# Five stages of a one-core network kernel regrouped: layernorm, the order of the first attention, softmax over heads, gated linear attention

### What does this kernel compute?

```python
x = x + attn_a(layernorm(x))  # 16 heads of 64, RoPE, causal softmax
x = x + ffn(layernorm(x))     # 8 experts mixed by a gate
x = x + attn_b(layernorm(x))  # attention over channels
x = x + ffn(layernorm(x))
x = x + attn_c(layernorm(x))  # scores / sqrt(8), softmax(axis=1): over the 16 heads
x = x + mix(layernorm(x))
x = x + linear(layernorm(x))  # 16 heads of 8, below
x = x + mix(layernorm(x))

# linear: n is its input
x_norm = (n - mu) / sqrt(var + eps) * ln_g + ln_b
q, k, v = split(x_norm @ qkv_w.T + qkv_b)
gate = sigmoid(n @ gate_w.T + gate_b)
gate = gate / (mean(gate, -1) + eps)
q, k = elu(q * gate) + 1, elu(k * gate) + 1
out = (q @ cumsum(k v)) / (q @ cumsum(k) + eps) @ proj_w.T + proj_b   # by head
```

### What does the change do?

The layernorm centres with one matrix (identity less the mean), keeps the result in PSUM, takes the variance as a full matmul, and 1/sqrt as exp(-0.5 ln) over the whole tile. The plan of the first attention places items by step of the pair: preparations of a pair begin at step 25 of the pair before, its 40 maxima go to 31 steps (30 to 38, then 39 to 8 and 9 to 20 of the next), and chunk 2 of the first pair is prepared ahead of the first step. In the softmax over heads GpSimd scales 5 heads and VectorE 11, the partial sums become 4 where 5 were summed, and the matmuls for them go in two halves, the first behind the third fill. The gated projections take their reciprocals by ln and exp on ScalarE, and their loops are interleaved. In the linear attention the scores use four row groups of 32 rows, ScalarE spreads the queries for four tiles at once, GpSimd has no work, and division, projection and addition go along in the loop, which is unrolled.

```diff
...
+                def centre(c):
+                    nc.tensor.matmul(cen[:, c], const["centre"][:], x[:, chunk(c)],
+                                     start=True, stop=True).then_inc(norm.centred, 1)
+                def variance(c):
                     pe.wait_ge(norm.squared, b + c + 1)
...
+                    nc.tensor.matmul(var[:, c], const["mean"][:], sq[:, chunk(c)], start=True,
+                                     stop=True).then_inc(norm.var, 1)
+                centre(0)
+                centre(1)
+                for c in range(NC):
+                    if c + 2 < NC:
+                        centre(c + 2)
+                    variance(c)
...
+                nc.scalar.preload_act_table_set("natural_log_exp_and_others")
                 def square(c):
                     act.wait_ge(norm.centred, b + c + 1)
-                    nc.scalar.activation(sq[:, chunk(c)], cen[:, chunk(c)], ACT.Square).then_inc(norm.squared, 1)
+                    nc.scalar.activation(sq[:, chunk(c)], cen[:, c], ACT.Square).then_inc(norm.squared, 1)
                 def root(c):
                     act.wait_ge(norm.var, b + c + 1)
-                    nc.scalar.activation(std[:, c], var[:, c, 0:4], ACT.Sqrt, bias=const["eps"][:]).then_inc(norm.std, 1)
+                    nc.scalar.activation(log[:, chunk(c)], var[:, c], ACT.Ln, bias=const["eps"][:]).then_inc(norm.logged, 1)
+                    act.wait_ge(norm.logged, b + c + 1)
+                    nc.scalar.activation(rstd[:, chunk(c)], log[:, chunk(c)], ACT.Exp, scale=-0.5).then_inc(norm.rooted, 1)
                 square(0)
...
+                square(1)
+                for c in range(NC):
+                    if c + 2 < NC:
+                        square(c + 2)
+                    root(c)
...
+                for c in range(NC):
+                    dve.wait_ge(norm.rooted, b + c + 1)
+                    nc.vector.tensor_tensor(out[:, chunk(c)], cen[:, c], rstd[:, chunk(c)],
                                             ALU.mult).then_inc(norm.out, 1)
...
+    order = [(c, kt) for c in range(NC) for kt in range(4 * c + 4)]
+    steps = [(p,) + s for p in range(PAIRS) for s in order]
     ahead = {}
...
+    def place(p, k, item):
+        i = len(order) * p + k
+        if 0 <= i < len(steps):
+            ahead.setdefault(steps[i], []).append(item)
+    def spread(p, first, last, items):
+        for i, item in enumerate(items):
+            place(p, first + i * (last + 1 - first) // len(items), item)
+    def prepared(p, c, rope, turned, hi, v):
+        for k, item in zip((rope, turned, hi, hi, v), (("rope", "dve", p, c), ("turned", None, p, c), ("hi", None, p, c),
+                                                       ("lo", None, p, c), ("v", "dve", p, c))):
+            place(p, k, item)
+    full = len(order)
     for p in range(PAIRS):
         if p:
...
+            prepared(p, 0, 25 - full, 27 - full, 28 - full, 30 - full)
+            spread(p, 30 - full, 32 - full, maxima(p, 0))
+            place(p, 34 - full, turn(p, 0))
+            prepared(p, 1, 29 - full, 31 - full, 32 - full, 33 - full)
+            spread(p, 33 - full, 38 - full, maxima(p, 1))
+            place(p, 0, turn(p, 1))
+            prepared(p, 2, 33 - full, 35 - full, 36 - full, 37 - full)
+            prepared(p, 3, 37 - full, 39 - full, 0, 2)
+            spread(p, 39 - full, 8, maxima(p, 2))
+        else:
+            prepared(p, 3, 0, 2, 3, 2)
+            spread(p, 0, 8, maxima(p, 2))
+        place(p, 10, turn(p, 2))
+        spread(p, 9, 20, maxima(p, 3))
+        place(p, 22, turn(p, 3))
+    plan = [item for c in range(3) for _, item in prepare(0, c)]
+    plan += maxima(0, 0) + [turn(0, 0)] + maxima(0, 1) + [turn(0, 1)]
...
-        ADDS = 3
+        ADDS = 4
+        POOL_HEADS = 5
         POOL_QUAD = 2
...
-                    e = ex[:, g % 2, 4 * POOL_QUAD:4 * POOL_QUAD + 4]
-                    nc.gpsimd.tensor_tensor(e, e, rtot[:, None, :].broadcast_to([P, 4, CW]),
+                    e = ex[:, g % 2, 4 * POOL_QUAD:4 * POOL_QUAD + POOL_HEADS]
+                    nc.gpsimd.tensor_tensor(e, e, rtot[:, None, :].broadcast_to([P, POOL_HEADS, CW]),
...
-                    if r == POOL_QUAD:
+                    if r >= POOL_QUAD:
                         pe.wait_ge(pool_scaled, g + 1)
-                    else:
+                    if r != POOL_QUAD:
                         pe.wait_ge(scaled, len(DVE_QUADS) * g + DVE_QUADS.index(r) + 1)
...
+                def sum_half(g, half):
+                    pe.wait_ge(added, ADDS * g + 3 + half)
+                    if g and half == 0:
                         pe.wait_ge(copied, g)
                         pe.wait_ge(scaled, len(DVE_QUADS) * g)
...
+                    for i in (2 * half, 2 * half + 1):
+                        last = nc.tensor.matmul(total[:], const["ident"][:], part[:, i], start=(i == 0), stop=(i == 3))
+                    if half:
+                        last.then_inc(totalled, 1)
...
-                        if j == 1 and g + 1 < GROUPS:
-                            sum_first(g + 1)
+                        if j == 2 and g + 1 < GROUPS:
+                            sum_half(g + 1, 0)
                     if g + 1 < GROUPS:
-                        sum_rest(g + 1)
+                        sum_half(g + 1, 1)
...
-                    nc.vector.tensor_tensor(part[:, 0:3], part[:, 0:3], part[:, 4:7], ALU.add).then_inc(added, 1)
+                    for i in (0, 2):
+                        nc.vector.tensor_tensor(part[:, i:i + 2], part[:, i:i + 2], part[:, i + 4:i + 6],
+                                                ALU.add).then_inc(added, 1)
                 def scale_heads(g):
                     dve.wait_ge(inverted, g + 1)
                     for r in DVE_QUADS:
-                        e = ex[:, g % 2, 4 * r:4 * r + 4]
-                        nc.vector.tensor_tensor(e, e, total[:, None, :].broadcast_to([P, 4, CW]),
+                        first = 4 * POOL_QUAD + POOL_HEADS if r > POOL_QUAD else 4 * r
+                        e = ex[:, g % 2, first:4 * r + 4]
+                        nc.vector.tensor_tensor(e, e, total[:, None, :].broadcast_to([P, 4 * r + 4 - first, CW]),
...
+                nc.scalar.preload_act_table_set("natural_log_exp_and_others")
+                for c in range(NC):
+                    act.wait_ge(mean_ps, c + 1)
+                    nc.scalar.activation(log_mean[:, chunk(c)], ps[:, c], ACT.Ln, bias=const["eps"][:]).then_inc(logged, 1)
+                    act.wait_ge(logged, c + 1)
+                    nc.scalar.activation(rsum[:, chunk(c)], log_mean[:, chunk(c)], ACT.Exp, scale=-1.0).then_inc(inverted, 1)
                 for i, (m, c) in enumerate(items):
+                    act.wait_ge(lin_done, i + 1)
+                    if i >= 2:
+                        act.wait_ge(ex_done, i - 1)
+                    nc.scalar.activation(low[:, m], lin[:, m, chunk(c)], ACT.Relu, scale=-1.0).then_inc(low_done, 1)
                     act.wait_ge(low_done, i + 1)
-                    nc.scalar.activation(ex[:, m, chunk(c)], low[:, m, chunk(c)], ACT.Exp).then_inc(ex_done, 1)
+                    nc.scalar.activation(ex[:, m, chunk(c)], low[:, m], ACT.Exp, scale=-1.0).then_inc(ex_done, 1)
...
+                nc.gpsimd.memset(v_pad[:], 0.0).then_inc(cleared, 1)
                 nc.gpsimd.memset(v_ext[:, :, P:2 * P], 1.0).then_inc(ones_in, 1)
+                pool.wait_ge(cleared, 1)
+                for g in range(4):
+                    pool.wait_ge(v_in, g + 1)
+                    for r in range(4):
+                        src = v_ext[:, 4 * g:4 * g + 4, 0:P].rearrange("p t (j r d) -> p t j r d", j=4, r=4)[:, :, :, r]
+                        nc.gpsimd.tensor_copy(v_pad[:, 4 * g:4 * g + 4, 4 * r:4 * r + 4, HD * r:HD * r + HD],
+                                              src).then_inc(v_padded, 1)
+                pool.wait_ge(ones_in, 1)
+                pool.wait_ge(v_padded, 16)
...
+                for c in range(NC):
+                    gained_by_norm(c)
+                for c in range(NC):
+                    normed_gate(c)
+                    linear(2 * c)
+                    linear(2 * c + 1)
+                    if c == 1:
+                        for g in range(4):
+                            values(g)
+                    if c >= 2:
+                        elu(2 * c - 4)
+                        elu(2 * c - 3)
+                for i in range(4, len(items)):
+                    elu(i)
...
+                def scores(t):
+                    if t % 4 == 0:
+                        pe.wait_ge(spread, t + 4)
+                    if t:
+                        pe.wait_ge(masked, 2 * t)
+                    for j in range(4):
+                        rows = slice(32 * j, 32 * j + 32)
+                        last = nc.tensor.matmul(qk[:, j], k[rows, tile(t)], q_spread[rows, t].rearrange("p r q -> p (r q)"),
```

(128 more changed lines are left out.)

251 lines of the change are left out of this document (42 added, 209 removed).

### Where does the old version spend its time?

How to read it: one execution, slowest core, us unless ns; L and a number is a source line. 1 busy time by engine, 2 the same in 40 slices (tenths; PEclk the granted TensorE clock), 3 DMA queues, 4 the chain that set the end, 5 groups by cost and what they waited for, 6 DMA issues and landing times. The chain is left out here.

```text
span 2799.2 us, 36055 instructions
## 1 busy us (share of the span) xinstructions
PE 2478.7 (89%) x13989; PEld 949.5 (34%) x13989; DVE 1985.2 (71%) x1660; ACT 1554.3 (56%) x1906; POOL 1003.4 (36%) x496
## 2 busy tenths in 40 slices
PE   5999899999989977485999999999999999987696
PEld 3444444444444433232222222222222222224353
DVE  4545645455454614734999999999999999977767
ACT  1333343333334333135988898889988999842111
POOL 0676676767668660000222222222222222211111
PEclk7999999999999989777999999999999999998798
DMA  2010100001010010004011111111011110100000
GB/s 73 20 25 13 35 16 21 19 18 25 20 28 16 17 47 36 0 5 81 12 16 16 15 25 16 16 16 25 14 15 16 15 14 15 16 17 0 1 0 16
DMA packets 214161, 56.59 MB, mean 20 GB/s; under 512 B 196976, under 2 KB 208368, under 8 KB 213360
## 3 DMA queue, kind: packets, MB, share of 16 engines
q1 hardware_dynamic: 213136, 54.21, 9.8%
q10 hardware_dynamic: 864, 0.20, 0.0%
HBM read 29.06 MB, written 4.19 MB: 12 GB/s over the span
## 5 line engine op out<-in xcount | busy, mean ns | idle before, releaser
L855 POOL TENSOR_TENSOR hs_exps<-hs_exps,hs_r_total 128x2048 f32<-128x2048 f32 x64 | 291.8, 4559 | 937.3 <-ACT hs_r_total L1012 937.3
L511 ACT ACTIVATE aa_probs<-aa_slot 128x1024 f32<-128x1024 f32 (+1 forms) x320 | 286.5, 895 | 545.6 <-PE aa_slot L442 313.4
L539 POOL TENSOR_TENSOR aa_den<-aa_den,aa_probs 128x1024 f32<-128x1024 f32 (+3 forms) x264 | 526.3, 1994 | 138.9 <-ACT aa_probs L511 113.6
L994 ACT ACTIVATE hs_rounded<-hs_slot 128x1024 bf16<-128x1024 f32 x512 | 492.6, 1054 | 49.1 <-PE hs_slot L912 49.1
L1002 ACT ACTIVATE hs_exps<-hs_slot 128x1024 f32<-128x1024 f32 x512 | 474.1, 1040 | 4.2 <-PE hs_slot L912 3.8
L1065 DVE TENSOR_TENSOR hs_exps<-hs_exps,hs_total 128x2048 f32<-128x2048 f32 x192 | 427.7, 2283 | 64.4 <-ACT hs_total L1009 64.4
L912 PE MATMUL hs_slot<-l1a_q_stack,l1a_k_tile 48*128 48x512 bf16 x2048 | 358.4, 388 | 25.2 <-PEq L688 18.4
L603 DVE TENSOR_REDUCE aa_part_max<-aa_slot 128x2 f32<-128x1024 f32 (+3 forms) x288 | 298.1, 1085 | 100.6 <-PE aa_slot L419 100.4
L904 PE MATMUL hs_slot<-hs_maxima,net_w_neg_ident_bf 128*128 128x512 bf16 x1024 | 296.9, 384 | 36.3 <-DVE hs_maxima L1048 36.3
L455 PE MATMUL aa_acc_y<-aa_probs,aa_values 128*64 128x512 f32 (+3 forms) x1280 | 303.9, 553 | 0.0
L1056 DVE TENSOR_TENSOR hs_part_sums<-hs_exps 128x2048 f32<-128x2048 f32 x128 | 287.2, 2284 | 7.6 <-ACT hs_exps L1002 7.6
(11 more groups left out here) (204 smaller groups left out, 2918.0 us busy)
## 6 DMA issues: line engine op xcount, KB each, us to landing
aa_across_swapped<-aa_across SPq DMA_DIRECT2D x128, 128.0 KB, 2.3
l1a_k_tile<-part_scratch SPq DMA_DIRECT2D x756, 16.0 KB
l_w_ff_tw<-in_ff_tw SPq DMA_DIRECT2D x2, 2048.0 KB, 9.9
l1a_v_padded<-l1a_v_by_token SPq DMA_DIRECT2D x256, 16.0 KB, 2.0
part_scratch<-ph_parts SPq DMA_DIRECT2D x8, 384.0 KB, 3.7
l1a_q_stack<-part_scratch SPq DMA_DIRECT2D x48, 64.0 KB
trig_w_trig<-in_trig SPq DMA_DIRECT2D x1, 2048.0 KB, 8.2
aa_weights<-in_aa_pairs SPq DMA_DIRECT2D x8, 192.0 KB, 2.5
```

The costliest lines, as they stand in the source:

```text
L511: nc.scalar.activation(probs_of(step[2:])[:, :, a:], sl[:, :, a:], ACT.Exp, scale=1.0 / 8.0).then_inc(act_read, 1)
L539: nc.gpsimd.tensor_tensor(dst, dst, src, ALU.add).then_inc(added, 1)
L855: nc.gpsimd.tensor_tensor(e, e, rtot[:, None, :].broadcast_to([P, 4, CW]), ALU.mult).then_inc(pool_scaled, 1)
L994: nc.scalar.activation(rounded[:, g % 2, places(j)], slot[:, no % SLOTS], ACT.Copy).then_inc(read, 1)
```

### How fast was the old version?

| | us |
|---|---|
| median of 3 runs | 2813.86 |
| profiled execution: time, span | 2801.0, 2799.2 |
| PE, DVE, ACT, POOL busy in the span | 2478.7, 1985.2, 1554.3, 1003.4 |
| first attention, about 40 to 1020: a pair of heads | about 120 |
| softmax over heads: from one scaling by VectorE (1703.21) to the next (1721.66) | 18.45 |
| the layernorm from 2562.70 to the end of its last product, 2575.26 | 12.6 |
| gated projections, 2575.6 to the last result of 2614.91 + 0.68 | 40.0 |
| linear attention: from one tile's key copy (2652.71) to that of the tile after next (2667.58) | 14.87 |
| linear attention: last reciprocals and products, 2742.5 to about 2761 | 18 |

### What happened to the run time?

New time over old: 0.9503, so faster.

The changed kernel took 2669.93 us (median of 4 runs, 2661.92 to 2673.36) beside 2810.38 us of the kernel before (2795.91 to 2817.29). The ratio is 0.9503, with a 95% interval of 0.9458 to 0.9548. The profiled execution of it took 2671.98 us, with a span of 2669.9 us.

A forecast was written before the change was run, and what follows sets the result against it. The prediction took each stage to be bounded by another engine and summed stage by stage: first attention -18, softmax over heads -27, linear attention -38 and -20, projections -15, layernorms -18, from 2813.86 to 2676 us, range 2640 to 2715.

The forecast's parts named there:

- The linear attention: Linear attention: scores about 1.5 us and 5 us a tile, -38 us over 16; reciprocals and slow start go, -20 us.
- The forecast's other case: Linear attention: if the row groups don't overlap, the loop stays near 7 us and the time is about 2705 us.
- The gated projections: Gated projections: four reciprocals, 13.4 us, become short ScalarE work, -15 us.
- The softmax over heads: Softmax over heads: VectorE's period falls from 18.45 to about 18.05 us, times 64, -27 us.
- The layernorms: Nine layernorms of 12.6 us: tiny matmuls and diagonal go, ScalarE gets twelve 0.6 us passes each, -18 us.
- 2 us each: Layernorms: each of the nine gets 2 us shorter, -18 us together.
- The first attention: First attention: less TensorE idle in 8 pairs, minus the cost of a third chunk of early preparations, -18 us.
- I take 3 us of the idle time in each of 8 pairs: First attention: of 8 us TensorE idle per pair, mostly from bunched maxima, 3 us goes in each of 8 pairs.
- The earlier preparation: First attention: a third chunk of preparations before the first step costs 6 us.
- The forecast's way to the other side: First attention: spread maxima make TensorE wait 0.5 us at every step; 320 steps cost 160 us, ending at about 2855 us.

### Why was the prediction right, and which of its terms were not?

The forecast was 2676 us, the sum of five terms, and 2669.9 us was measured, 140 us less than the 2810.4 us of the kernel before. (The terms as given add up to 2678 us, and the 0.4 us a group of the softmax over heads to 26 us and not 27; neither matters here.) The main cause of the gain is the work on the linear attention and its projections. With these two stages put back alone, the kernel took 2743.7 us, 74 us more, and the two stages 187.6 us for 111.2. That is more than half of the 140 us.

1. **The linear attention (forecast -58 us, measured -60).** The forecast said that four row groups would run side by side and make the scores of a tile short (about 1.5 us for 3.9, and 5 us a tile for 7.45). Right: the scores take 1.14 us for 3.70. Most tiles take 4.2 us, and four tiles with a projection and a turning of the keys among them 19.7 us where they took 29.8:

```profile
2653.66:2683.42 29.76, 27.02 (x317) 16.35 (x317) 19.88 (x13) 2.81 (x12) 3.60 (x20) 1.00 0.00 0
2567.85:2587.50 19.65, 18.38 (x319) 12.06 (x318) 12.66 (x18) 5.75 (x13) 0.00 (x0) 1.00 0.01 3
```

   So the loop gives 2.5 us a tile, 40 us over 16 tiles (38 were forecast), and the rest of the 60 us, 20 us as forecast, lies at its start and end: the division, projection and addition that stood as 18 us behind the loop, four reciprocals of 3.34 us in a row among them, now run within it. With all scores on one row group, at the same sizes and counts, a tile at full clock took 6.78 us, 2.55 us more than the 4.23 us of the changed kernel: that is the overlap. The other 0.7 us of such a tile fits a wait that the forecast did not name. In the kernel before, TensorE stood still ahead of the scores of nearly every tile until GpSimd had padded the values, 0.58 and 0.78 us in turn:

```profile
2661.21 3.67 PE L1611 MATMUL la_qk<-la_q_spread,la_k_tile 128*128 128x512 f32 x8 [0.78 <-POOL la_v_padded L1594]
```

   The forecast's other case, row groups that don't overlap, was a loop near 7 us and a time of about 2705 us. The loop was right (6.78 us), the time was not: that kernel took 2742.9 us, since it also got less of the clock (0.78 in the stage for 0.94). The Trainium skill, page "TensorE: Matmul & The Clock Gate", section "Measured speedup vs the span model", gives 3.07 times for four matmuls of 32 rows by 512 columns on four row groups; this case's trace has 3.70 / 1.14 = 3.2 times, and agrees.

2. **The gated projections (forecast -15 us, measured -14).** Four reciprocals of 3.35 us each on VectorE became a logarithm and an exponential on ScalarE of 0.67 and 0.63 us, and the stage fell from 40.0 to 26.0 us. The loops of this stage were interleaved in the same change, and no run tells the two apart.

3. **The softmax over heads (forecast -27 us, measured -26).** The forecast took VectorE as what sets the period of 18.45 us, with a wait for the inverted total of 0.9 us, and both parts of the change as shorter ways round that loop. Right in size, and both count: with GpSimd scaling four heads again the stage took 1197.9 us, between 1181.9 after and 1208.2 before. The fifth head is 16 us and the shorter sums on TensorE are 10 us. VectorE's saving of 0.53 us in a group came back by only 0.25 us; VectorE then waits 0.28 to 0.39 us for the inverted total again, so a second loop of nearly the same length probably bounds the group. No run tried that.

4. **The layernorms (forecast -18 us, measured -32 in the two traces).** The term that was mis-sized is "2 us each". It took every layernorm at full clock, and there it was a little low: 12.75 us became 10.02 us, 2.7 us. But of the eight blocks three took 19.5 us, two of them with 0.59 of the clock granted (the third had 0.74), and became 12.2 to 12.9 us: about 7 us each. With fewer passes there is less for the half clock to stretch: in one of them TensorE was busy for 18.3 us and is now for 10.0, where at full clock it was 11.1 and is 7.1. How many layernorms meet the half clock changes from one execution to another. With the old layernorms put back only one of the eight blocks was that slow, and all eight took 128.9 us for the 108.6 of the changed kernel, 20 us more; the kernel took 2693.0 us, 23 us more by the medians and 34 us by the ratio to the kernel before. So the term is worth 20 to 34 us, and the upper part of that is the clock.

5. **The first attention (forecast -18 us, measured about -11).** The step that failed is "I take 3 us of the idle time in each of 8 pairs". A pair's idle time on TensorE fell from 8.1 to 6.8 us at full clock, and the pair from 120.2 to 118.7 us. The forecast counted the waits that bunched maxima cause and overlooked one that the new plan makes: the rotated sum of chunk 3 stands at the last step of a pair, only two steps behind the rope that its DMA follows. VectorE waits for that DMA, the next maximum is late, and TensorE waits 1.4 to 2.6 us for its slot. With that sum two steps later, and the halves that are made from it behind it, a pair took 116.9 us, the stage 977.3 us for 1006.1 and the kernel 2643.5 us for 2669.9. More than half of this is the clock: most pairs with the gap had 0.97 to 0.99 of it granted, and the half clock lay right behind the gap; without the gap the pairs had all of it. The earlier preparation costs 5 us ahead of the first step (37.5 to 42.8 us; 6 us were forecast), and the last pair, which prepares nothing for a next one, gained 7.6 us (121.7 to 114.1), which was not forecast. With the old plan put back alone, the kernel took 2681.1 us: the plan is worth about 11 us by the medians and 15 us by the ratios, though the two traces that lay before me first showed +0.8 us. I had concluded from them that it was worth nothing, and that was wrong: the old plan's stage took 1005.3 us in one execution and 1014.6 us in another, by the granted clock. The forecast's way to the other side, 0.5 us of waiting at each of 320 steps and 2855 us, didn't come: the pairs became shorter.

That the total came within 6 us is in part luck: the layernorms gave more than forecast, by 2 to 14 us in the traces, and the first attention less, by about 7 us, and the two offset each other. What stays open: the exact worth of the plan (the ratios are 0.9555 with the old plan and 0.9503 with the new, and their intervals overlap), how much of the layernorms' term is the clock, and why the granted clock fell where TensorE had not been idle (below).

### What carries over to other kernels?

Small contractions that stand in series with other engines' work are worth placing on different row groups: 2.55 us of every tile here. When items are spread over a pipeline, look for the one that waits for a DMA: everything behind it on its engine waits too, and the engine that needs the buffers of those items stops (one sum, with what is made from it, moved by two steps: 29 us of its stage). Compare stages at like granted clock before a small difference between two traces is believed; here one and the same schedule differed by 9 us, and the same eight blocks of layernorms by 11 us.

### What did the runs show of the hardware that was not expected?

The granted clock fell although TensorE was never idle. With all scores on one row group TensorE was busy for 13.00 of 13.00 us, at 0.65 of the clock (2.4 GHz in part, 1.2 GHz in part). The fall itself lies in that stretch; the windows before and after it have the full and the half clock, with TensorE busy all the time:

```profile
2582.00:2590.00 8.00, 8.00 (x82) 4.45 (x81) 2.98 (x4) 0.68 (x2) 0.00 (x0) 1.00 0.00 0
2591.00:2597.00 6.00, 6.00 (x70) 4.00 (x69) 2.55 (x3) 0.00 (x0) 0.00 (x0) 0.50 0.01 3
```

The stage took 153.5 us where 16 tiles of 2.55 us more would have made 126. In the first attention the clock fell behind a stretch with little work. Here TensorE was busy for 0.38 of 3 us, and the half clock followed (kernel after):

```profile
554.00:557.00 3.00, 0.38 (x5) 0.05 (x1) 3.00 (x3) 0.82 (x1) 0.68 (x1) 1.00 0.01 3
558.00:564.00 6.00, 5.92 (x40) 3.78 (x40) 1.68 (x3) 1.88 (x3) 5.01 (x4) 0.50 0.01 3
```

A gap at a like boundary, in the kernel with all scores on one row group, had TensorE busy for 0.96 of 3 us and was not followed by a fall:

```profile
189.00:192.00 3.00, 0.96 (x9) 0.28 (x5) 3.00 (x3) 1.58 (x3) 2.07 (x1) 1.00 0.00 0
193.00:199.00 6.00, 6.00 (x60) 3.76 (x58) 3.24 (x4) 1.80 (x3) 5.66 (x4) 1.00 0.02 3
```

So what TensorE did before was different in the two falls, a gap did not always bring one, and no run here tells what decides.

VectorE was held up by a memset on GpSimd. In the gated projections of the changed kernel the four scalings of 128x512 took these times, as the view of their line shows (minimum, median and maximum in ns):

```profile
L1513 DVE TENSOR_SCALAR gp_gained<-gla_normed_twice,l1b_w_la_vec x4: 528/1318/7160, 2523.9 to 2533.4; 128x512 f32<-128x512 f32 x4
```

The timeline of that stretch shows what ran beside them:

```profile
2523.82 6.92 POOL L1498 MEMSET gla_v_padded<- 128x8192 f32 x1 [34.89 <-POOLq L71]
...
2523.86 10.09 DVE L1513 TENSOR_SCALAR gp_gained<-gla_normed_twice,l1b_w_la_vec 128x512 f32<-128x512 f32 x4 [0.39 <-PEq L71]
```

One of them took 7.16 us, about as long as the memset that had begun 0.04 us earlier (6.92 us), and one that ran free took 0.53 us. The Trainium skill, page "SBUF — State Buffer", section "SBUF: two separate sides", calls the pair of ports that the two engines share an exclusive lock: whichever starts first has it for the whole instruction. It says so of VectorE instructions that use both ports. This trace agrees on the times, and no run here shows which ports were used. The four took 10.1 us together for 3.4 us before the change, beside a memset of 1.80 us, and the stage still gained 14 us.
